# First cross attention of a fused transformer kernel: two of 13 chunks of the score maxima take another way, over ScalarE and GpSimd

**Profiler page.** One profiled execution on the slowest core, in us unless ns is written; L12 is line 12 of the kernel. 1 busy time (PEld: TensorE's weight loads), 2 busy tenths in 40 slices (PEclk: granted clock), 3 DMA queues, 4 the chain that ended last, 5 costly groups with the idle time before them and its releaser, 6 DMA issues.

```text
span 3574.2 us, 54265 instructions
## 1 busy us (share of the span) xinstructions
PE 3211.0 (90%) x21028; PEld 1031.0 (29%) x21028; DVE 2737.0 (77%) x3420; ACT 1937.3 (54%) x2235; POOL 1630.2 (46%) x1055
## 2 busy tenths in 40 slices
PE   7978888888888889986899999999999999999993
PEld 3311111111111353333233333333333333333332
DVE  5689999999996547766777877777777777777636
ACT  4567777777778745442444444444444444444441
POOL 4300000000000205782667777777777777777770
PEclk9889999999999989998999999999999999999996
DMA  1010000000000000000000000000000000000000
GB/s 60 1 39 1 1 1 1 1 1 1 1 1 1 23 14 1 0 0 12 1 1 1 1 1 1 1 1 1 1 1 1 1 1 1 1 1 1 1 1 6
DMA packets 8047, 16.72 MB, mean 5 GB/s; under 512 B 994, under 2 KB 4323, under 8 KB 7683
## 3 DMA queue, kind: packets, MB, share of 16 engines
q1 hardware_dynamic: 7810, 13.49, 1.2%
HBM read 12.97 MB, written 0.52 MB: 4 GB/s over the span
## 4 chain that ended last, share of the span: by engine, by line
PE 72%; DVE 19%; issue 4%; ACT 2%; POOL 1%; DMA 0%; SPq 0%; DVEq 0%; POOLq 0%; ACTq 0%
PE ps_o L420 30%; PE ps_s L420 26%; PE ps_m L420 12%; DVE mpart L954 6%; DVE arena_a L1118 5%; PE ps_t L420 4%; DVE mpart L956 3%; DVE mx L1050 1%; ACT probs L1307 1%; ACT arena_b L1307 1%; DVE ps_t L1140 1%; DVE recip L1155 1%; DVE arena_b L1042 0%; POOL arena_d L1563 0%; DMA arena_c<-in_ctx_t 0%
## 5 line engine op out<-in xcount | busy, mean ns | idle before, releaser
L1118 DVE TENSOR_REDUCE arena_a<-ps_m 128x2 f32<-128x988 f32 x798 | 943.2, 1182 | 355.9 <-PE ps_m L420 352.9
L1457 ACT ACTIVATE probs<-ps_s 128x1024 f32<-128x1024 f32 x408 | 404.7, 1022 | 609.5 <-PE ps_s L420 609.5
L954 DVE TENSOR_REDUCE mpart<-ps_m 128x2 f32<-128x988 f32 x551 | 650.2, 1180 | 57.4 <-PE ps_m L420 33.1
L420 PE MATMUL ps_s<-arena_b,arena_c 64*128 64x512 f16 x4896 | 671.0, 377 | 0.0
L1457 ACT ACTIVATE arena_a<-ps_s 128x1024 f32<-128x1024 f32 x408 | 404.7, 1021 | 314.1 <-PE ps_s L420 314.1
L1307 ACT ACTIVATE probs<-ps_s 128x1024 f32<-128x1024 f32 x408 | 401.6, 1022 | 150.8 <-PE ps_s L420 149.5
L1307 ACT ACTIVATE arena_b<-ps_s 128x1024 f32<-128x1024 f32 x408 | 399.9, 1021 | 84.5 <-PE ps_s L420 83.2
L1528 POOL MEMSET shift_rows<- 128x512 f16 x1 | 0.5, 525 | 914.3 <-DVE arena_b L952 914.3
L420 PE MATMUL ps_o<-probs,arena_a 128*64 128x512 f32 x1632 | 409.1, 608 | 0.0
L956 DVE TENSOR_REDUCE mpart<-ps_t 128x1 f32<-128x494 f32 x553 | 368.7, 667 | 51.4 <-PE ps_m L420 17.8
L420 PE MATMUL ps_o<-arena_a 128*64 128x512 f32 x1632 | 401.4, 600 | 0.0
(11 more groups left out here) (251 smaller groups left out, 3397.2 us busy)
## 6 DMA issues: line engine op xcount, KB each, us to landing
arena_c<-in_ctx_t SPq DMA_DIRECT2D x4, 816.0 KB, 8.3
arena_e<-in_wq_s SPq DMA_DIRECT2D x1, 1024.0 KB, 4.8
arena_d<-in_qw SPq DMA_DIRECT2D x1, 576.0 KB, 4.9
x<-in_x SPq DMA_DIRECT2D x1, 512.0 KB, 4.2
arena_e<-in_wff SPq DMA_DIRECT2D x1, 512.0 KB, 5.7
arena_d<-in_wo_s SPq DMA_DIRECT2D x1, 512.0 KB, 4.1
arena_d<-in_wq_c SPq DMA_DIRECT2D x1, 512.0 KB, 3.2
arena_d<-in_wo_c SPq DMA_DIRECT2D x1, 512.0 KB, 4.1
```

The source lines that it names most:

```text
L420: return pe.matmul(o, l, r, start=start, stop=stop, skip_group_check=True)
L954: dve.tensor_reduce(mpart0[:, b % 2, i:i + 2], max_pair0, AX.X, ALU.max).then_inc(sem("m0_free"), 1)
L1118: dve.tensor_reduce(mpart1[:, h % 2, 2 * p:2 * p + 2], pair1(e)[:, :, 0:MW], AX.X, ALU.max).then_inc(sem("m1_free"), 1)
L1457: act.activation(probs1[n % NSLOT1], ps_s[:, n % 2, :], ACT.Exp).then_inc(sem("p1_exp"), 1)
```

**Starting point.**

| what | value |
|---|---|
| median of 3 | 3603.26 us (3583.05 to 3604.11) |
| profiled execution, its own time | 3575.97 us |
| its span | 3574.2 us |
| mean granted TensorE clock | 0.969 |
| busy TensorE / VectorE / ScalarE / GpSimd | 3211.0 / 2737.0 / 1937.3 / 1630.2 us |

**Task.**

```python
def _L0_xattn_ref(query, key, value, Wq, bq, Wk, bk, Wv, bv, Wo, bo):
    ...
    q = split_heads(query @ Wq.T + bq)
    k = split_heads(key @ Wk.T + bk)
    v = split_heads(value @ Wv.T + bv)
    attn = jnp.einsum('bhsd,bhtd->bhst', q, k) / jnp.sqrt(jnp.float32(Hd))
    attn = jax.nn.softmax(attn, axis=-1)
    out = jnp.einsum('bhst,bhtd->bhsd', attn, v)
    out = out.transpose(0, 2, 1, 3).reshape(B, -1, D)
    return out @ Wo.T + bo
...
x = x + _L0_xattn_ref(_layernorm(x, axis=-1), ctx_1024, ctx_1024, ...)
x = x + _L0_ffn_ref(_layernorm(x, axis=-1), ...)
x = x + _L1_xattn_ref(_layernorm(x, axis=-1), ctx_1024, ...)
x = x + _L1_ffn_ref(_layernorm(x, axis=-1), ...)
```

**Patch.** For blocks from the second on, VectorE reduces 11 of the 13 chunks. The other two (32 of 208 items of a block) are written by TensorE into the two halves of `ps_s`, between key tiles of the block before, as 8 "copy" steps in a sequence of 59 steps (SEQ0); ScalarE copies each half to SBUF, and GpSimd folds the two copies by max(x - y, 0) + y from 2 x 988 values down to 2 x 124 per partition. VectorE then reduces the folded values of a query tile (four heads of 124) in `final0`, before the last combination of its parts. The places of the maxima events are spread over the 59 steps.

```diff
--- before.py
+++ after.py
@@ -69,13 +69,42 @@
 MBUF0 = 2
 
 
+def chunks0(b):
+
+    return NCH if b == 0 else NCH - 2
+
+
+FOLD0 = 124
+
+
+COPIES0 = [(b, t, jp) for b in range(1, NB0) for t in range(4) for jp in range(2)]
+
+
+def sequence0():
+
+    seq = []
+    for b in range(NB0):
+        for kt in range(KT):
+            seq.append(("kt", b * KT + kt))
+            for c in range(8 * b, min(8 * b + 8, len(COPIES0))):
+                if 1 + (c - 8 * b) * 61 // 10 == kt:
+                    seq.append(("copy", c))
+    return seq
+
+
+SEQ0 = sequence0()
+KT_AT0 = {n: s for s, (kind, n) in enumerate(SEQ0) if kind == "kt"}
+COPY_AT0 = {n: s for s, (kind, n) in enumerate(SEQ0) if kind == "copy"}
+SEQ_PER0 = KT + 8
+
+
 def max_events0():
 
     events, ends = [], []
     for b in range(NB0):
-        i = 0
-        while i < PER0:
-            n = 2 if len(events) % 2 == 0 and i % (4 * NCH) + 2 <= 4 * NCH else 1
+        i, nc = 0, chunks0(b)
+        while i < 16 * nc:
+            n = 2 if len(events) % 2 == 0 and i % (4 * nc) + 2 <= 4 * nc else 1
             events.append(("max", b, i, n))
             if i == 0 and b:
                 events.append(("shift", b - 1, 0, 1))
@@ -87,14 +116,16 @@
 
 EVENTS0, ENDS0 = max_events0()
 SHIFT_AT0 = {b: e for e, (kind, b, _, _) in enumerate(EVENTS0) if kind == "shift"}
-ITEMS_TO0 = [sum(n for _, _, _, n in EVENTS0[ENDS0[0]:e]) for e in range(len(EVENTS0))]
 LEAD0 = 2.5
 
 
 def max_due0(e):
 
-    s = ITEMS_TO0[e] / (PER0 + 1)
-    return KT * s * (1 - LEAD0 / KT) if s < 1 else KT * s - LEAD0
+    kind, b, i, _ = EVENTS0[e]
+    if kind == "shift":
+        b, i = b + 1, 0
+    start, end = SEQ_PER0 * (b - 1) - (LEAD0 if b > 1 else 0), SEQ_PER0 * b - LEAD0
+    return start + (end - start) * i / (16 * chunks0(b) + 1)
 
 
 CHUNKS_S = [(t, c0, min(HALF, P * (t + 1) - c0)) for t in range(NT) for c0 in range(0, P * (t + 1), HALF)]
@@ -218,6 +249,7 @@
         k0 = view(arena_a, 0, [G0 * CTXP], F16)
         q0 = view(arena_b, 0, [G0 * T], F16)
         probs0 = [probs[:, i, :] for i in range(3)] + [view(arena_b, G0 * T // 2 + 2 * HALF * i, [2 * HALF]) for i in range(3)]
+        cbuf0 = [view(arena_b, 5120 + 2 * MW * i, [2, MW]) for i in range(3)]
         ctx_t = view(arena_c, 0, [CTXP])
         v0 = view(arena_d, 0, [KT, H * 9])
         o0 = view(arena_e, 0, [G0, T])
@@ -306,6 +338,8 @@
         hm_tmp = [probs[:, 0, 512 + 256 * i:768 + 256 * i].bitcast(F16) for i in range(2)]
         k_tmp = [probs[:, 0, 512 * i:512 * i + 512] for i in range(2)]
         hn = probs[:, 0, :].rearrange("p (t d) -> p t d", t=NT)
+        cbuf0.append(xn[:, :, :].rearrange("p a b -> p (a b)")[:, 0:2 * MW].rearrange("p (a b) -> p a b", a=2))
+        mfold0 = xt[:, 0:2 * 4 * FOLD0].rearrange("p (u j c) -> p u j c", u=2, j=4)
         y_tmp = [probs[:, 1, 512 * i:512 * i + 512] for i in range(2)]
 
 
@@ -471,8 +505,8 @@
                         last = mm(bank[0][:, t * P:(t + 1) * P], shift_rows[:, t * P:(t + 1) * P], ident16[:, :])
                 else:
                     for n in range(items):
-                        i = at + n
-                        t, c, j = i // (4 * NCH), i // 4 % NCH, i % 4
+                        i, nc = at + n, chunks0(b)
+                        t, c, j = i // (4 * nc), i // 4 % nc, i % 4
                         r, g = slice(32 * j, 32 * j + 32), b // 2
                         q = g * T + b % 2 * HALF + t * P
                         last = mm(bank[n][:, 0:MW], q0[r, q:q + P], k0[r, g * CTXP + MAT[c]:g * CTXP + MAT[c] + MW])
@@ -484,14 +518,32 @@
                 g = b // 2
                 if kt == 0:
                     pe.wait_ge(sem("m0_free"), SHIFT_AT0[b] + 1)
-                if n:
-                    pe.wait_ge(sem("p0_exp"), 2 * n + hp - 1)
                 for j in range(2 * hp, 2 * hp + 2):
                     r = slice(32 * j, 32 * j + 32)
                     last = mm(ps_s[:, hp, (j % 2) * HALF:(j % 2 + 1) * HALF], k0[r, g * CTXP + kt * P:g * CTXP + (kt + 1) * P],
                               q0[r, g * T + b % 2 * HALF:g * T + (b % 2 + 1) * HALF])
                 last.then_inc(sem("s0_mm"), 1)
 
+            def copied0(n, hp):
+
+                b, t, jp = COPIES0[n]
+                g, c = b // 2, NCH - 2 + hp
+                q = g * T + b % 2 * HALF + t * P
+                for f in range(2):
+                    r = slice(32 * (2 * jp + f), 32 * (2 * jp + f) + 32)
+                    last = mm(pair_s[hp][:, f, 0:MW], q0[r, q:q + P], k0[r, g * CTXP + MAT[c]:g * CTXP + MAT[c] + MW])
+                last.then_inc(sem("s0_mm"), 1)
+
+            def fill0(at, hp):
+
+                kind, n = SEQ0[at]
+                if at:
+                    pe.wait_ge(sem("p0_exp"), 2 * at + hp - 1)
+                if kind == "kt":
+                    scores0(n, hp)
+                else:
+                    copied0(n, hp)
+
             def pv0(n):
 
                 b, kt = divmod(n, KT)
@@ -499,7 +551,7 @@
                     if b:
                         pe.wait_ge(sem("o0_evac"), b)
                     mm(ps_o[:, :], zeros16[:, :], q0[:, 0:HALF], True, False)
-                pe.wait_ge(sem("p0_exp"), 2 * n + 2)
+                pe.wait_ge(sem("p0_exp"), 2 * KT_AT0[n] + 2)
                 for j in range(4):
                     h = 4 * (b // 2) + j
                     last = mm(ps_o[32 * j:32 * j + 9, :], v0[:, kt, 9 * h:9 * h + 9],
@@ -536,16 +588,19 @@
                     issued += 1
 
             max_events_due(due[SHIFT_AT0[0]])
-            scores0(0, 0)
-            scores0(0, 1)
-            for n in range(KTS0):
-                if n + 1 < KTS0:
-                    scores0(n + 1, 0)
-                    max_events_due(n + 0.25)
-                    scores0(n + 1, 1)
-                    max_events_due(n + 0.5)
+            fill0(0, 0)
+            fill0(0, 1)
+            for s, (kind, n) in enumerate(SEQ0):
+                if s + 1 < len(SEQ0):
+                    fill0(s + 1, 0)
+                    max_events_due(s + 0.25)
+                    fill0(s + 1, 1)
+                    max_events_due(s + 0.5)
+                if kind == "copy":
+                    max_events_due(s + 1)
+                    continue
                 pv0(n)
-                max_events_due(n + 1)
+                max_events_due(s + 1)
                 at = n - (NB0 - 1) * KT
                 if 6 <= at < 6 + 3 * 7 and at % 3 == 0:
                     sums0(at // 3 - 2, spare[(at // 3 - 2) % 2])
@@ -938,28 +993,36 @@
             def final0(e):
 
                 _, b, i, _ = EVENTS0[e]
-                t = i // (4 * NCH)
+                t = i // (4 * chunks0(b))
+                at, tile = t * 4 * NCH, 4 * (b - 1) + t
                 dve.wait_ge(sem("m0_free"), e + 1)
-                part = mpart0[:, b % 2, t * 4 * NCH:(t + 1) * 4 * NCH].rearrange("p (c j) -> p j c", j=4)
+                if b:
+                    dve.wait_ge(sem("m0_fold"), 2 * tile + 2)
+                    dve.tensor_reduce(mpart0[:, b % 2, at + 4 * (NCH - 2):at + 4 * (NCH - 1)], mfold0[:, tile % 2], AX.X, ALU.max)\
+                        .then_inc(sem("m0_merge"), 1)
+                    dve.wait_ge(sem("m0_merge"), tile + 1)
+                part = mpart0[:, b % 2, at:at + 4 * (NCH - (b > 0))].rearrange("p (c j) -> p j c", j=4)
                 dve.tensor_reduce(rows4[:, t, :, ROW_SHIFT0], part, AX.X, ALU.max, negate=True).then_inc(sem("m0_final"), 1)
 
             whole = None
             for e, (kind, b, i, items) in enumerate(EVENTS0):
+                tile_items = 4 * chunks0(b)
+                at = i // tile_items * 4 * NCH + i % tile_items
                 dve.wait_ge(sem("m0_mm"), e + 1)
                 bank = max_bank0[e % MBUF0][0]
                 if kind == "shift":
                     q = q0[:, (b // 2) * T + b % 2 * HALF:(b // 2) * T + (b % 2 + 1) * HALF]
                     dve.tensor_tensor(q, bank, q, ALU.add).then_inc(sem("m0_free"), 1)
                 elif items == 2:
-                    dve.tensor_reduce(mpart0[:, b % 2, i:i + 2], max_pair0, AX.X, ALU.max).then_inc(sem("m0_free"), 1)
+                    dve.tensor_reduce(mpart0[:, b % 2, at:at + 2], max_pair0, AX.X, ALU.max).then_inc(sem("m0_free"), 1)
                 else:
-                    dve.tensor_reduce(mpart0[:, b % 2, i:i + 1], bank[:, 0:MW], AX.X, ALU.max).then_inc(sem("m0_free"), 1)
+                    dve.tensor_reduce(mpart0[:, b % 2, at:at + 1], bank[:, 0:MW], AX.X, ALU.max).then_inc(sem("m0_free"), 1)
                 if whole is not None:
                     final0(whole)
                     whole = None
-                if kind == "max" and (i + items) % (4 * NCH) == 0:
+                if kind == "max" and (i + items) % tile_items == 0:
                     whole = e
-                if whole is not None and b == NB0 - 1 and i + items == PER0:
+                if whole is not None and b == NB0 - 1 and i + items == 4 * tile_items:
                     final0(whole)
```

(34 more changed lines are left out.)

**Forecast.** ScalarE was to become the limit at 118 to 119 us a block, 121 with coupling; 2 us of visible waits made 123 to 124, saving 4.5 us times seven blocks, 31 us: 3572 us, between 3532 and 3615.

**After the run.** The edit cost 3.9% of the run time.

The kernel became slower: 3734.87 us (median of 4, 3723.14 to 3740.90) against 3603.22 us, a ratio of 1.039 with a 95% interval of 1.0354 to 1.0426. The profiled execution has a span of 3721.0 us, 146.8 us more than before, and a mean granted TensorE clock of 0.932 instead of 0.969.

What follows compares the result with a forecast made beforehand.

Steps and rivals of the forecast that it cites:

- VectorE sets the pace before: In blocks from the second on, before the change: VectorE's reductions fill the whole window, 128 us a block.
- The block without waits, 121 us: Blocks from the second on: VectorE 111 us, ScalarE the limit at 118 to 119 us, 121 us with TensorE coupling them.
- The price of the fold: On GpSimd: 8.4 us of two-input operations, about 2.3 us of compares, with links some 11.5 us; eight are 92 us.
- The two-input terms: Six GpSimd operations of a fold, 988, 494 and 248 wide, two each, at 2.13 us per 1000 elements plus 0.18: 8.4 us.
- The wait of VectorE: Before a tile's final reduction VectorE waits for the fold, perhaps 2 to 4 us on a block's first two tiles.
- The count of the steps: The copy completing a tile stands only 3 to 5 sequence steps, 2 us each, before the tile's final reduction.
- the share that shows: Of VectorE's waits for the folds, 2 us per block lengthen the block, making 123 to 124 us.
- The strongest way to the other side: GpSimd compares at 3.4 ns per element: fold 15.5 us, block about 134 us, kernel 3645 us; slower had chance 0.19.

**Why the prediction was wrong.**

I predicted 3572 us, between 3532 and 3615, and gave 0.19 to a slower kernel; it took 3734.9 us.

The main cause of the slowdown: the folding of two copied chunks on GpSimd (a fold) takes 14.0 us, starts within 1 us of the copy that it needs, and ends after VectorE needs it, at every query tile. VectorE stands idle for 134.1 us in 28 such waits, and TensorE and ScalarE stop with it; TensorE then runs at half clock for a while, some 12 us behind the wait at 608 to 613 us of the trace. With the wait alone taken away, and the copies, the folds and a reduction of the same size left in (so that two chunks are missing from the maximum), the kernel took 3521.5 us, 1.7% less than before the change.

- **VectorE sets the pace before: right.** Of its 129 us a block 9 went with the two chunks, once it did not have to wait for the folds.
- **The block without waits, 121 us: right in number, in part by luck.** I had VectorE down to 111 us, ScalarE up to 118 to 119 us as the new limit, and 121 us with some loss by coupling; without the waits a block measured 120.1 us. But ScalarE was not full: it was busy for 112 us of 119, and VectorE for 106. I had priced an activation at 1 us because 80 of them took 80 us, and the same row has ScalarE busy for only 73.3 us of these. ScalarE's copies were 992 ns each and cost nothing that shows.
- **The price of the fold: too low.** I put 11.5 us, of which 2.3 us for the three compares, by the rate at which GpSimd's memset writes (at that rate they come to 1.5 us, or 2.0 us with 0.18 us for each, so the sum was loose too). They measured 2674, 1441 and 825 ns, 4.9 us together, about 2.5 ns per element, above the 2.1 ns of its operations with two inputs. The two-input terms were right (8.4 us forecast; 2.27 + 2.29, 1.24 + 1.23, 0.72 + 0.71 us in one fold of the trace). The row that pointed to it was in the trace of before: 596 ns for 124 elements. I used it only for the slower case, as 3.4 ns per element. The Trainium skill, "GPSIMD Engine Reference", section "Engine selection", calls operations with one input "roughly line-rate"; the 2674 ns for 988 elements contradict that for this compare, and the measurement decides.
- **The wait of VectorE: the step that failed.** I named this wait. I counted from the copy that completes a tile, 3 to 5 steps of 2 us ahead of VectorE's final reduction, and gave it 2 to 4 us on the first two tiles of a block, with 2 us a block to show. It was 7.5, 6.0, 4.9 and 1.8 us on the four tiles in most blocks, 19.2 us a block on average, and none of it was hidden. The count of the steps was not at fault: in all 28 tiles the fold started within 1 us of the last copy, so there was hardly any queue on GpSimd, and VectorE came some 7.2, 8.3, 9.4 and 12.4 us behind that copy (11.2 to 11.7 us in the first block). Two terms failed. One is the fold's price: by these distances a fold of 11.5 us would have left some 10 us of waits in most blocks (an estimate), about half of what there were, and without the compares (a fold of 8.9 us, the kernel at 3563.4 us) 1.8 us a block were left. The other is the share that shows: I let most of the wait be hidden, and a block without waits took 29.1 us less than one with 19.2 us of them.
- **The clock: not in the sum at all.** A wait of 5 us did not cost 5 us. Without compares 1.8 us of waits a block stand beside 3.9 us more than without any; after the change 19.2 us of waits stand beside 29.1 us. With products of zeros put on TensorE into the waits of three tiles, which kept its clock up (0.94 instead of 0.87) and left the waits as long (20.1 us a block), the kernel took 3698.8 us, 1.031 of before instead of 1.039, and a block 4.8 us less. So of the 9.9 us beyond the waits, some 4.8 us go with the lowered clock; what makes up the rest no run shows (the clock was still not full, and the engines have to restart). The Trainium skill, "TensorE: Matmul & The Clock Gate", section "The HAM clock gate", says that an idle TensorE is set to half rate and returns to full rate after sustained work; the trace agrees: 5.12 us of idle time at 610 to 615 us, then 0.50 until about 627 us.
- **The strongest way to the other side: right in kind, too small.** My case for a slower kernel had a fold of 15.5 us and put a block at 134 us and the kernel at 3645 us, from GpSimd's total work and waits at each tile. The fold was shorter than that, and the block took 149.2 us. GpSimd's total was not the limit: with VectorE's final reductions of three tiles of four moved back by 12 events (about 12 us) and the same folds, the kernel took 3562.4 us.

So in its seven blocks the change lost 204 us (7 x 29.1) to the late folds and what follows from them, against 62 us (7 x 8.9) that it gained by relieving VectorE; the difference is the 142 us by which the seven blocks grew in the trace. My forecast had 49 us of gain (7 blocks from 128 to 121 us) and 14 to 21 us of waits, and so almost nothing on the other side.

**What to carry to other kernels.**

When work moves to a slower engine, compare when its result is needed with when it can be there: here the distance from the last input to the reader, 7 to 12 us, with the 14 us of the whole chain of operations. That the sum of its work fits in a block says little. Here 107 us of work in 120 us were harmless, and a result that came 5 us late four times a block cost 29 us. Price every operation of the chain from a row of its own kind; the one row of a one-input operation pointed to the compares' price. Move the reader first: giving the readers of three tiles of four about 12 us more turned 1.039 into 0.995. A wait that stops TensorE can cost more than its length, here 29.1 us for 19.2 us, and some 4.8 us of it went with the half clock on which TensorE starts again.

**What the runs showed of the hardware.**

- A GpSimd compare with an immediate on f32, 128 partitions: 2674, 1441 and 825 ns for 988, 494 and 248 elements, which is 2.5 ns per element (1233 ns more for 494 more) and 0.2 us. Subtraction and addition of two tensors: 2270 to 2290, 1228 to 1240 and 708 to 718 ns. One input was slower than two.
- GpSimd at work on SBUF hardly slowed the others: VectorE's reductions from PSUM took 1180 and 668 ns with it and 1180 and 667 ns without, ScalarE's exponentials 1024 to 1030 ns with it and 1021 to 1022 ns without.
- Two dependent operations of GpSimd in a fold followed each other with 0.08 us between the end of one and the start of the next (363.18 and 363.26 us in the kernel after).
- TensorE idled for 5.12 us up to 615.07 us of the kernel after; in windows of 4 us from 612 us on the granted clock was 0.73, 0.50, 0.50, 0.56, and then 1.00, though TensorE was busy for 3.3 to 4.0 us of each of the three from 616 to 628 us. At half clock eight instructions of the product with the values took 1.90 us instead of 1.05 us.
- The first shift came between 201.5 us and 223.6 us in kernels whose part before it does nearly the same. Not explained here; I compare blocks between shifts for that reason.
